# A long convolution on one core: half of x transposed in 32x32 blocks on VectorE and by DMA instead of on TensorE

## What was changed

The tiles of x in the chip's memory now hold a window: the last 1024 positions of channel w and the first 1024 of channel w+1. The second half of a window is transposed on TensorE as before, in two groups a step instead of four. The first half is turned in 32x32 blocks by VectorE (two instructions a step), stored to a DRAM scratch by one DMA of 512 KB and read back by four DMAs of 128 KB, which puts the blocks in their places on other partitions. ScalarE then makes its high part from that tile, and GpSimd its low part. SyncE's order of a step changes with it. The prologue's first channel is still transposed on TensorE. The index table of the mask shrinks to 512 entries.

```diff
@@ tiles
-        U = [[sb(f"u{r}{p}", [P, NB, P], F32R) for p in ("hi", "lo")] for r in range(UNROLL)]
-        UF = sb("u_f32", [P, 2, 512])
+        V = [sb(f"v{i}", [P, 4, NB // 2, QUAD]) for i in range(2)]
+        W = [sb(f"w{i}", [P, 4, NB // 2, QUAD]) for i in range(2)]
+        U = [[sb(f"u{i}{p}", [P, NB, P], F32R) for p in ("hi", "lo")] for i in range(2)]
...
+        blocks = nc.dram_tensor("blocks", [2, P, 4, NB // 2 * QUAD], F32, kind="Internal")
...
-        INPUT_GROUPS = ((0, 1), (2,), (3,), ())
+        INPUT_GROUPS = ((0,), (1,), (), ())
@@ SyncE
+            def move_blocks(w, i):
+                eng.wait_ge(blocks_turned, w * 2)
+                scratch = blocks[i, :, :, :]
+                eng.dma_start(scratch.rearrange("p a n -> p (a n)"), V[i][:, :, :, :].rearrange("p a m b -> p (a m b)")).then_inc(blocks_out, 16)
+                eng.wait_ge(blocks_out, w * 16)
+                for a in range(4):
+                    eng.dma_start(W[i][QUAD * a:QUAD * (a + 1), :, :, :].rearrange("p i m b -> p i (m b)"),
+                                  scratch[:, a, :].rearrange("(i p) n -> p i n", i=4)).then_inc(blocks_in[i], 16)
...
             def step(k, u, q):
-                r = (u + 3) % UNROLL
+                if exists(k, 2) and not first(k):
+                    eng.wait_ge(u_split, k * 2 + 2)
+                if exists(k, 2):
+                    load_toeplitz(k + 2, (u + 2) % UNROLL)
                 if exists(k, 3) and not first(k):
-                    eng.wait_ge(written, k * 16 + PAD_WRITES)
-                    eng.dma_start(x_sb[r][:, :], channel_of(x, k + 3)).then_inc(x_loaded[r], 16)
+                    r = (u + 3) % UNROLL
+                    eng.wait_ge(written, k * 16 + (PAD_WRITES + 16))
...
+                        eng.dma_start(x_sb[r][:, :], window_of(x, k + 3)).then_inc(x_loaded[r], 16)
+                if exists(k, 2):
+                    move_blocks(k + 2, u % 2)
                 if exists(k, 3):
-                    store_k(r, group_no(k, 4))
-                if not first(k):
-                    for d in range(4) if final(k) else (3,):
-
+                    store_k(k + 3, (u + 3) % UNROLL)
...
-                if exists(k, 3):
-                    if not first(k):
-                        eng.wait_ge(y_ready, k * 8 + 4)
-                    load_toeplitz(k + 3, r)
+                eng.wait_ge(y_out, k * 8 + (12 + Y_CREDIT))
...
+                    eng.dma_start(window_of(out, k), x_sb[u][:, :]).then_inc(written, 16)
@@ GpSimd, at the end of a step
+                if exists(k, 1) and not first(k):
+                    for g in range(2):
+                        eng.wait_ge(u_hi_done, k * 2 + (g + 1))
+                        eng.tensor_tensor(split_blocks(u + 1, 1, g), moved_blocks(u + 1, g), split_blocks(u + 1, 0, g).bitcast(F32),
+                                          ALU.subtract).then_inc(u_split, 1)
@@ ScalarE
+            def u_hi(w, g):
+                eng.activation(split_blocks(w, 0, g), moved_blocks(w, g), ACT.Copy).then_inc(u_hi_done, 1)
...
+                    if exists(k, 1) and not first(k) and d in (1, 2):
+                        if d == 1:
+                            eng.wait_ge(blocks_in[(u + 1) % 2], gathers(quad_of(k, q), u, 1) * 64)
+                        u_hi(u + 1, d - 1)
@@ VectorE
+            def turn_blocks(r, g):
+                source = x_sb[r][:, 512 * g:512 * (g + 1)].rearrange("p (m a c) -> p m a c", m=NM, a=4)
+                eng.transpose(V[r % 2][:, :, NM * g:NM * (g + 1), :].rearrange("p a m b -> p m a b"), source).then_inc(blocks_turned, 1)
...
                     if exists(k, 2):
+                        if d < 2:
+                            if d == 0:
+                                eng.wait_ge(x_loaded[(u + 2) % UNROLL], (landings(quad_of(k, q), u, 2) + 1) * 16)
+                                if not first(k):
+                                    eng.wait_ge(blocks_in[u % 2], gathers(quad_of(k, q), u, 0) * 64)
+                            turn_blocks((u + 2) % UNROLL, d)
                         for g in INPUT_GROUPS[d]:
-                            u_lo(group_no(k, g), group_no(pk, g) % 2, g, (u + 2) % UNROLL)
+                            split_lo(group_no(k, g), group_no(pk, g) % 2, earlier(u + 1, 1, g), earlier(u + 1, 0, g))
@@ TensorE
                 for d in range(4):
                     if not first(k):
+                        if d % 2 == 0:
+                            eng.wait_ge(u_split, k * 2 + (d // 2 + 1))
                         begin(d, True)
...
                         for g in INPUT_GROUPS[d]:
-                            input_group(g, (u + 2) % UNROLL, group_no(k, g), group_no(pk, g) % 2)
+                            input_group(g, u + 1, group_no(k, g), group_no(pk, g) % 2)
```

More of the change, by code:

```diff
@@ L40 @@
 NQ = CH + 1
-PRO_GROUPS = 6
 SPLIT_CREDIT = 2
@@ L46 @@
 TABLE_SLOTS = ((0,), (1,), (2,), (3, 4))
-LAST_STORES = 3
+LAST_STORES = 4
 PAD_WRITES = 16
 K_COPIES = 16
+QUAD = 32
+PRO_GROUPS = 4
 Y_CREDIT = 4
@@ L59, in build @@
     HP = H + UNROLL
+    HALF = L // 2
+    NM = NB // 4
     assert B == P and N == 64 and H <= P and H % UNROLL == 0 and QUADS >= 2 and NCH == 8
@@ L95, in build @@
         zero = sb("zero", [P, 2, P])
-        pos = sb("pos", [P, L])
+        pos = sb("pos", [P, 512])
         len_i = sb("len_i", [P, 1], I32)
@@ L168, in build @@
         hi_done = sem("hi_done")
-        first_turned = sem("first_turned")
         splits = sem("splits")
+        b0_turned = sem("b0_turned")
+        b0_hi = sem("b0_hi")
+        blocks_turned = sem("blocks_turned")
+        blocks_out = sem("blocks_out")
+        u_hi_done = sem("u_hi_done")
+        u_split = sem("u_split")
         copied = sem("copied")
@@ L180, in build @@
         t_loaded = [sem(f"t_loaded{r}") for r in range(UNROLL)]
+        blocks_in = [sem(f"blocks_in{i}") for i in range(2)]
         def first(k):
@@ L192, in exists, with last_window, landings, quad_of @@
             return not isinstance(k, int) or k + lead < H
-        INPUT_GROUPS = ((0, 1), (2,), (3,), ())
-        PROLOGUE_GROUPS = ((False, 0), (False, 1), (False, 2), (False, 3), (True, 0), (True, 1))
-        assert len(PROLOGUE_GROUPS) == PRO_GROUPS
+        INPUT_GROUPS = ((0,), (1,), (), ())
+        def last_window(k, lead):
+            return isinstance(k, int) and k + lead == H - 1
+        def landings(quad, u, lead):
+            return quad + (u + lead + (1 if (u + lead) % UNROLL == UNROLL - 1 else 0)) // UNROLL
+        def quad_of(k, q):
+            return q if q is not None else -1 if first(k) else QUADS - 1
+        def gathers(quad, u, lead):
+            return quad * 2 + (u + lead + 1) // 2
+        def group_no(k, j):
+            return k * 3 + (PRO_GROUPS + 3 + j)
+        def moved_blocks(w, g):
+            return W[w % 2][:, :, NM * g:NM * (g + 1), :].rearrange("p i m b -> p m i b")
+        def later(w, i, g):
+            return U[w % 2][i][:, NM * g:NM * (g + 1), :].rearrange("p j b -> p (j b)")
+        def earlier(w, i, g):
+            return later(w, i, 2 + g)
+        def split_blocks(w, i, g):
+            return U[w % 2][i][:, NM * g:NM * (g + 1), :].rearrange("p m (i b) -> p m i b", i=4)
         def y_no(k, d, old):
@@ L222, in turn_no @@
             return k * 7 + (4 + 2 * d if old else 3 + 2 * d)
-        def group_no(k, g):
-            return k * 5 + (PRO_GROUPS + 5 + g)
         def table_pieces(k, u, d, q):
@@ L306, in _, with window_of @@
             eng.dma_start(len_i[:, :], lengths.rearrange("(b o) -> b o", o=1)).then_inc(len_in, 16)
-            for h in range(UNROLL - 1):
-                eng.dma_start(x_sb[h][:, :], x[:, h, :]).then_inc(x_loaded[h], 16)
+            eng.dma_start(x_sb[UNROLL - 1][:, HALF:], x[:, 0, 0:HALF]).then_inc(x_loaded[UNROLL - 1], 16)
+            def window_of(tensor, w):
+                shifted = bass.AP(tensor.tensor, tensor.offset + HALF, [[H * L, P], [L, H - 1], [1, L]])
+                return shifted[:, bass.ds(w, 1), :].rearrange("b o l -> b (o l)")
+            for w in range(UNROLL - 1):
+                eng.dma_start(x_sb[w][:, :], window_of(x, w)).then_inc(x_loaded[w], 16)
             eng.wait_ge(consts_ready, 1)
@@ L312, in _, with store_k @@
             eng.wait_ge(written, PAD_WRITES)
-            def store_k(r, group):
-                eng.wait_ge(splits, group + (SPLIT_CREDIT + 1))
+            def store_k(h, r):
+                eng.wait_ge(splits, h + (SPLIT_CREDIT + 3) if isinstance(h, int) and h < 2 else group_no(h - 3, 2) + (SPLIT_CREDIT + 1))
                 eng.dma_start(k_pad[r, :, :, P:P + CH],
@@ L340, in step @@
+            store_k(0, 0)
+            load_toeplitz(0, 0)
+            store_k(1, 1)
             def step(k, u, q):
-                r = (u + 3) % UNROLL
+                if exists(k, 2) and not first(k):
+                    eng.wait_ge(u_split, k * 2 + 2)
+                if exists(k, 2):
+                    load_toeplitz(k + 2, (u + 2) % UNROLL)
```

(136 more changed lines are left out.)

## What the kernel has to compute

```python
def _get_kernel(log_dt, C, log_A_real, A_imag, length):
    Cc = C[..., 0] + 1j * C[..., 1]
    dt = jnp.exp(log_dt)
    A = -jnp.exp(log_A_real) + 1j * A_imag
    dtA = A * dt[:, None]
    P = dtA[:, :, None] * jnp.arange(length, dtype=jnp.float32)
    Cs = Cc * (jnp.exp(dtA) - 1.0) / A
    return 2.0 * jnp.einsum('hn,hnl->hl', Cs, jnp.exp(P)).real

mask = (jnp.arange(Lq) < length[:, None]).astype(u.dtype)
u_m = u * mask[:, None, :]
y = irfft(rfft(u_m, n=2 * Lq) * rfft(kernel, n=2 * Lq), n=2 * Lq)[..., :Lq]
y = (y + u_m * D[:, None]) * mask[:, None, :]
return x + y
```

## Where the time went without the edit

| | before |
|---|---|
| time, median of 3 runs | 1741.27 us (1741.22 to 1741.59) |
| the profiled execution, own time | 1741.18 us |
| its span | 1739.5 us |
| TensorE busy (matmuls) | 1702.5 us, 98% of the span |
| VectorE busy | 1298.4 us, 75% |
| ScalarE busy | 976.1 us, 56% |
| GpSimd busy | 745.4 us, 43% |
| DMA queue of SyncE | 306.42 MB, 51.6% of 16 engines' span |
| chain that ended last | TensorE 97%, VectorE 2% |

### Profiler output for the unedited kernel

How to read it: one execution, slowest core, us unless ns; L and a number is a source line. 1 busy time by engine, 2 the same in 40 slices (tenths; PEclk the granted TensorE clock), 3 DMA queues, 4 the chain that set the end, 5 groups by cost and what they waited for, 6 DMA issues and landing times.

```text
span 1739.5 us, 44283 instructions
## 1 busy us (share of the span) xinstructions
PE 1702.5 (98%) x12164; PEld 1688.3 (97%) x12164; DVE 1298.4 (75%) x3538; ACT 976.1 (56%) x2965; POOL 745.4 (43%) x1538
## 2 busy tenths in 40 slices
PE   3999999999999999999999999999999999999998
PEld 2999999999999999999999999999999999999998
DVE  7777777777777777777777777777777777777774
ACT  3555555555555555555555555555555555555553
POOL 5445434444444444344444344444444443544430
PEclk9999999999999999999999999999999999999999
DMA  3455655655555555455445545545554554555453
GB/s 91 139 169 187 181 181 173 188 182 173 190 180 180 180 181 189 165 190 186 174 177 186 187 166 192 182 175 187 177 187 169 187 192 167 186 180 184 166 195 128
DMA packets 81183, 306.58 MB, mean 176 GB/s; under 512 B 10897, under 2 KB 48402, under 8 KB 48530
## 3 DMA queue, kind: packets, MB, share of 16 engines
q1 hardware_dynamic: 81170, 306.42, 51.6%
HBM read 167.90 MB, written 138.48 MB: 176 GB/s over the span
## 4 chain that ended last, share of the span: by engine, by line
PE 97%; DVE 2%; ACT 0%; issue 0%; SPq 0%; DMA 0%; POOL 0%; ACTq 0%; DVEq 0%; POOLq 0%
PE ps_y L795 76%; PE ps_split L821 13%; PE ps_state L866 6%; PE ps_split L813 2%; PE ps_split L814 1%; DVE pair L635 0%; DVE pair L629 0%; DVE dve_prod L273 0%; ACT state_t L517 0%; DVE readout_real L691 0%; DMA d_in<-in_L_cond_D 0%; DVE state L750 0%; DVE red L572 0%; DVE e_t L592 0%; ACT readout_real L493 0%
## 5 line engine op out<-in xcount | busy, mean ns | idle before, releaser
L795 PE MATMUL ps_y<-readout_decay,state 128*128 128x384 f32 (+1 forms) x2688 | 658.5, 353 | 3.2 <-DVE state L750 3.2
L293 POOL TENSOR_TENSOR readout_decay<-fold,lam_s 128x128 fp32r<-128x128 f32 x254 | 97.9, 407 | 861.1 <-PE ps_y L795 861.1
L523 ACT ACTIVATE state<-ps_state 128x128 fp32r<-128x128 f32 x896 | 247.1, 276 | 384.5 <-PE ps_state L866 375.1
L757 DVE COPY_PREDICATED x<-mask,ps_y 128x256 f32<-128x256 uint8 x1024 | 450.7, 440 | 0.4 <-issue 0.4
L795 PEld LDWEIGHTS ps_y<-readout_decay,state 128*128 128x128 f32 x2688 | 422.9, 191 | 4.2 <-DVE state L750 4.2
L750 DVE TENSOR_TENSOR state<-ps_state,state 128x128 fp32r<-128x128 f32 x896 | 260.5, 291 | 217.9 <-ACT state L523 216.6
L517 ACT ACTIVATE state_t<-ps_y 128x128 f32<-128x128 f32 x896 | 248.3, 277 | 235.0 <-PE ps_y L795 235.0
L821 PE MATMUL ps_split<-ident,x 128*128 128x128 f32 x2048 | 289.8, 274 | 4.2 <-POOL u0lo L422 3.6
L821 PEld LDWEIGHTS ps_split<-ident,x 128*128 128x128 f32 x2048 | 244.5, 142 | 14.4 <-POOL u0lo L422 4.4
L866 PE MATMUL ps_state<-ident,state_t 128*128 128x128 f32 x896 | 247.0, 276 | 1.5 <-ACT state_t L517 1.5
L795 PE MATMUL ps_y<-toeplitz_proj_k,u0hi 128*128 128x256 f32 (+2 forms) x1024 | 235.7, 313 | 0.6 <-issue 0.6
(11 more groups left out here) (144 smaller groups left out, 2615.6 us busy)
## 6 DMA issues: line engine op xcount, KB each, us to landing
x<-in_x SPq DMA_DIRECT2D x128, 1024.0 KB, 5.5
out<-x SPq DMA_DIRECT2D x127, 1024.0 KB, 4.4
toeplitz_proj_k<-k_pad SPq DMA_DIRECT2D x256, 128.0 KB, 4.1
k_pad<-toeplitz_proj_k SPq DMA_DIRECT2D x128, 32.0 KB, 2.0
out<-x SPq DMA_DIRECT2D x1, 640.0 KB, 3.0
out<-x SPq DMA_DIRECT2D x3, 128.0 KB, 1.7
c_in<-in_L_cond_C SPq DMA_DIRECT2D x1, 64.0 KB
k_pad<-zero SPq DMA_DIRECT2D x1, 64.0 KB, 11.9
```

Of the source, the lines that this page charges most:

```text
L293: eng.tensor_tensor(QL[:, r, i, NQ:NQ + P].rearrange("p (a m) -> p a m", a=2), m, v[:, i, :, :], ALU.mult).then_inc(gen_ready, 1)
L523: eng.activation(S[:, pn % 4, 0, :], ps_state[pn % 2][:, 0:P], ACT.Copy).then_inc(s_hi, 1)
L757: eng.copy_predicated(x_sb[channel_place][:, cols], mask[:, cols], ps_y[number % 4][:, 0:CH]).then_inc(y_out, 1)
L795: ins = eng.matmul(dst, lhs[i == 2], rhs[i == 1], start=first and i == 0, stop=i == 2, skip_group_check=True)
```

## A guess before measuring

SyncE's serial DMA loop was to set the end: 4.6 + 6.8 + 1.8 + 0.6 = 13.8 us, with block-load delay 14.3 us; 127 steps plus some 20 us gave 1,836 us, lowered to 1815 us, between 1645 and 1960.

## Measured

The kernel now needs 16.3% more time.

| | before | changed |
|---|---|---|
| time, median | 1741.43 us (1741.22 to 1741.69) | 2026.17 us (2021.41 to 2027.66) |
| ratio | | 1.163, 95% interval 1.161 to 1.165 |

The account below looks back on a forecast made before the run.

Parts of the forecast that it names:

- The main cause: SyncE's DMA queue: each step becomes one serial loop, waiting for the block store to land; 14.3 us a step.
- an estimated half microsecond: SyncE's loop: block loads ahead of the window's store delay its landing, raising 13.8 us to 14.3 us.
- store of a window to the x load: SyncE's loop: the window's store must land before the next x load is issued, 4.57 us issue to issue.
- x load issued to block store landed: SyncE's loop: 5.5 us for the x load plus 1.3 us for the block store, 6.8 us.
- four block loads issued: SyncE's loop: issuing four block loads at an estimated 0.45 us each, 1.8 us.
- store of k, up to the next window's store: SyncE's loop: the store of k, put at 0.6 us, before the next window's store.
- 1.3 us for the block store: SyncE's queue: estimated extra landing time for half as many bytes more behind the 1,024 KB x load.
- some 20 us: Start and end of the kernel, added to 127 steps of 14.3 us.
- The step down from 1836 to 1815 us: Whole kernel: forecast set slightly under the summed 1,836 us, as issues may overlap.
- The rival, the store hidden in the x load's latency: SyncE's loop stays under 12.7 us, TensorE keeps the bound, 1655 us; chance of a faster kernel 0.34.
- The gain of TensorE: Eight fewer x transposes a step, 0.79 us, about 100 us over 127 steps; never waiting, it ends near 1640 us.

## Afterwards

### Why the prediction was wrong, and where it was right

**The main cause, which it named.** The kernel became 285 us slower because SyncE, which issues every DMA in one order, now waits in each step for a new store to land before it may issue anything else. That store of the turned blocks (512 KB) goes out behind a 1 MB load of x in the same queue and takes 7.5 us to land. With the wait for the previous window's store, the four block loads and the store of k (the kernel's Toeplitz taps) it closes a loop of 15.4 us in the traced step and 15.48 us on average, where a step took 13.5 us before (the span over 129 steps) and TensorE, with fewer transposes, needs less than that. Runs show it from two sides: with the block store issued ahead of the x load the kernel took 1761.0 us instead of 2026.2, and with block loads that read another scratch, and so need no wait, 1723.7 us, with all bytes still moved (the turned blocks are then left out of the products). With each of TensorE's eight remaining transposes a step done twice, so that it had as many as before, the kernel took 2025.2 us: TensorE no longer set the end. The swapped order is no full cure: it is still 20 us above the kernel before; x, now issued behind the block store, lands after 8.8 us, and VectorE waits 100.6 us for it.

**The size, which was off.** The prediction summed the loop to 13.8 us plus an estimated half microsecond, 14.3 us, and 1836 us of time; it then went under its own sum, to 1815 us, and ended its range at 1960. The time that was measured lies 190 us above that sum. Term by term, in the traced loop:

| from, to | forecast, us | traced, us |
|---|---|---|
| store of a window to the x load | 4.6 + 0.5 | 4.6 |
| x load issued to block store landed | 6.8 | 8.0 |
| four block loads issued | 1.8 | 1.9 |
| store of k, up to the next window's store | 0.6 | 0.9 |
| sum | 14.3 | 15.4 |

The step that failed is the second, the 6.8 us until the block store has landed. It added 1.3 us for the block store, a figure without a row, to the 5.5 us of an x load alone. The 1.3 us is what the trace shows (x lands 6.7 us after its issue, the block store 8.0 us after the same point). But the x load itself grew by 1.2 us, from 5.5 to 6.7, and did so in the run without the wait too (6.8), while without block transfers it was 5.4. So a landing time measured with nothing right behind it was used for a load that another transfer follows at once. The half microsecond that block loads were to add to the window's store did not come (4.63 us, where 4.57 us stood before), and the last term counted only the issue, 0.6 us, where the rows had 0.79 us from the start of k's store to that of the window's.

Over the whole span the 127 steps took 15.48 us each, 1.18 us more than 14.3, and that makes 150 of the 190 us. Nearly all of the rest is start and end: 58 us of the span lie outside these steps, and the prediction had put "some 20 us" there, without a row. The step down from 1836 to 1815 us had no row behind it either.

**The rival, the store hidden in the x load's latency.** It put the loop under 12.7 us and the kernel at 1655 us. The block store was not hidden: it landed 8.0 us after the x load's issue, 1.3 us after x itself. Even with the wait for it out of the loop the kernel took 1723.7 us, and without block transfers 1715.2 us.

**The gain of TensorE.** The prediction gave 100 us to a TensorE that never waits, near 1640 us. Without any block transfer the kernel took 1715.2 us, 26 us less than before. TensorE's weight loads there wait 77.1 us for VectorE's low part of the state, where they waited 4.2 us before. With each remaining transpose done twice, and still no transfers, the kernel took 1778.5 us: 63 us more instead of 100, and 34.5 us of waits. So some 43 us of the forecast gain were never there: by these two times, the transposes had run while the state was under way on ScalarE and VectorE. Another 35 us are waits that do not go when the transposes come back. The trace points to VectorE for most of them: 23 us lie right behind tiny instructions of VectorE, three of which take 0.57 to 0.60 us there, beside GpSimd's work, and 0.16 to 0.17 us before. No run changed that alone, so it is not shown.

**The sum of the outcome.** Engines alone -26 us (1715.2 against 1741.2), the added traffic +9 us (1723.7 against 1715.2), the wait for the block store +302 us (2026.2 against 1723.7): +285 us. The two times in the middle are of one run each, and both kernels leave the turned blocks out of the products; 9 us is no more than the spread of four runs of the swapped order.

**Why the place in the queue counts, and the wait has to stay.** The same 512 KB landed after 7.5 us behind the x load and after 3.7 us ahead of it. The Trainium skill, page "DMA: Bandwidth & Descriptors", section "Queues, rings and completion order", states that descriptors of one ring are taken in order, and the trace agrees. The Trainium skill, page "DMA: Bandwidth & Descriptors", section "Two DMAs through the same engine are not ordered", says that a load of what an earlier DMA stores needs a wait on that store's semaphore, the same queue being no substitute. No run here shows what happens otherwise; by that rule the store can be issued earlier, as in the swapped order, but the wait cannot be dropped.

### What to carry to other kernels

Before a round trip through DRAM is put on the engine that issues all other DMAs, write down that engine's issues and waits of one step as a loop and add up the landing times: a queue that is 69% busy can still set the time. Take a landing time from a queue in which the same transfers follow. Issue the store that something waits for ahead of the big load that is needed later, and then look for who waits for that load. And look at what an instruction that is taken from the busiest engine had been hiding: the part of it that filled a wait comes back as a wait.

### What the runs showed of the hardware

How long an x load of 1 MB takes to land depends on its neighbours in the queue: with no block transfers it landed after 5.4 us, with the 512 KB block store right behind it after 6.7, and with that store ahead and the block loads behind it after 8.8.

Some of VectorE's tiny instructions became over three times as long when they fell beside GpSimd's. The timelines of VectorE and GpSimd in the changed kernel, then before (start, us, work):

```profile
1005.04 0.58 DVE L741 CAST lam_s<-lam_f 128x8 fp32r<-128x8 f32 x1
1005.65 0.57 DVE L743 TENSOR_TENSOR lam_s<-lam_f,lam_s 128x8 fp32r<-128x8 f32 x1
1004.94 1.26 POOL L307 TENSOR_TENSOR prod<-xg_tab,y_tab 128x272 f32<-128x272 f32 x2 [0.16 <-POOL powers L310]
```

```profile
1015.16 0.17 DVE L681 CAST lam_s<-lam_f 128x8 fp32r<-128x8 f32 x1
1015.37 0.17 DVE L683 TENSOR_TENSOR lam_s<-lam_f,lam_s 128x8 fp32r<-128x8 f32 x1
1015.71 0.40 POOL L293 TENSOR_TENSOR readout_decay<-fold,lam_s 128x128 fp32r<-128x128 f32 x1 [4.81 <-PE ps_y L795]
```

Before, GpSimd waited for TensorE while VectorE did these eight elements a partition, at 0.17 us each; now it multiplies in the same time, and they take 0.58 and 0.57. The second of the two ends at 1006.22 us, GpSimd's pair at 1006.20. The Trainium skill, page "GPSIMD Engine Reference", section "8. Key points", says that the two engines share their interfaces to SBUF and contend in some of VectorE's instructions. These rows agree with that, but no run here changed it alone.
